# Dealing edges into bins: a chunk's row from steps between bins instead of a mask of closed chunks

### What is the reference?

```python
edge_index = jnp.stack([src, dst])
h = jnp.maximum(_layernorm(x, axis=-1), 0.0)
x = x + _L0_gnn_ref(h, edge_index, ...)        # mean of h[src] by dst, two 128x128 products
h = jnp.maximum(_layernorm(x, axis=-1), 0.0)
x = x + _L1_gnn_ref(h, ..., src, dst, edge_type_8)   # sums of h[src] by dst, weighted by relation
h = jnp.maximum(_layernorm(x, axis=-1), 0.0)
x = x + _L2_gnn_ref(h, edge_attr_16, edge_index, ...) # attention, summed by src
h = jnp.maximum(_layernorm(x, axis=-1), 0.0)
x = x + _L3_gnn_ref(h, src, dst)               # vals = h[dst]; segment_sum(vals, src)
```

### Which lines change?

The row of a chunk was taken from a mask of closed chunks, `begun - beyond`, against a value of each bin (`shift`, in a high and a low part). Now it is taken from `begun` against the step from a bin's value to the next one's (`step`), less the open chunk's value (`less`) by the mask of open chunks. `beyond` and `closed` fall away, and the two comparisons for `left` and `next` become one instruction over both tables. TensorE does four matmuls of one column in each deal where it did two. The ranking stage works out `step` with two more matmuls by a matrix `apart`, in each of its two turns.

```diff
@@ rank_phase, GpSimd's constants @@
+                ch.link(nc.gpsimd.memset(inside[:], 1.0))
+                keep_where(inside[:], ALU.is_ge, 0.0, NB - 1, [[0, 1]], -1)
+
+                ch.link(nc.gpsimd.memset(apart[:], 0.0))
+                keep_where(apart[:], ALU.not_equal, -1.0, 0, [[-1, BINS]])
+                keep_where(apart[:], ALU.not_equal, 1.0, 1, [[-1, BINS]])
@@ rank_phase, VectorE @@
-                    nc.vector.tensor_scalar(tcol[:, 3:4], tint[:, 2:3], 0.0, None, ALU.is_gt)
+                    nc.vector.tensor_scalar(tcol[:, 3:4], tint[:, 2:3], 0.0, None, ALU.is_equal)
...
                     for n in range(2):
-                        nc.vector.tensor_copy(shift[n][:], away[n + 1][:])
-                    nc.vector.memset(first[:, DEALS:], 0.0)
-                    nc.vector.tensor_scalar(first[:, 0:DEALS], filled, 1.0, None, ALU.add)
-                    ch.link(nc.vector.tensor_tensor(opened[:], filled, more[:], ALU.add))
-
-                    nc.vector.tensor_tensor(opened[:, DEALS - 1:], opened[:, DEALS - 1:], tcol[:, 3:4], ALU.add).then_inc(firsts_read, 1)
+                        last = nc.vector.tensor_scalar(less[n][:], away[n + 1][:], inside[:, 0:1], -1.0, ALU.mult, ALU.mult)
+                    last.then_inc(less_ready, 1)
+                    nc.vector.memset(marks[:, 1, DEALS:], 0.0)
+                    nc.vector.tensor_scalar(marks[:, 1, 0:DEALS], filled, 1.0, None, ALU.add)
+                    ch.link(nc.vector.tensor_tensor(marks[:, 0, 1:], filled, more[:], ALU.add))
+
+                    ch.link(nc.vector.tensor_tensor(marks[:, 0, DEALS:], marks[:, 0, DEALS:], tcol[:, 3:4], ALU.mult))
+                    dve.wait_ge(steps_ready, turn + 1)
+                    for n in range(2):
+                        last = nc.vector.tensor_copy(step[n][:], banks[1][0:BINS, 2 + n, 0:DEALS])
+                    last.then_inc(firsts_read, 1)
@@ rank_phase, TensorE @@
+                    pe.wait_ge(less_ready, turn + 1)
+                    for n in range(2):
+                        last = nc.tensor.matmul(banks[1][0:BINS, 2 + n, 0:DEALS], apart[:], (ranks_src if turn else ranks_dst)[4][n][:],
+                                                start=True, stop=True)
+                    last.then_inc(steps_ready, 1)
@@ Dealer.frame @@
-        if k:
-            dve.wait_ge(self.framed, k)
         cols = slice(lo * GC, hi * GC)
-        iota = self.iota[0:BINS, :].unsqueeze(1).to_broadcast([BINS, n, P])
-        of = lambda table, at: table[:, at:at + n].unsqueeze(2).to_broadcast([BINS, n, P])
-        nc.vector.tensor_tensor(self.beyond[:, 0:n, :], iota, of(self.opened, lo), ALU.is_ge).then_inc(self.parted, 1)
-        nc.vector.tensor_tensor(self.begun[:, 0:n, :], iota, of(self.first, lo), ALU.is_ge).then_inc(self.parted, 1)
-        nc.vector.tensor_tensor(self.left[b][:, 0:n, :], iota, of(self.opened, lo), ALU.is_equal)
-        nc.vector.tensor_tensor(self.next[b][:, 0:n, :], iota, of(self.first, lo + 1), ALU.is_equal)
+        iota = self.iota[0:BINS, :]
+        nc.vector.tensor_tensor(self.begun[b][:, 0:n, :], iota.unsqueeze(1).to_broadcast([BINS, n, P]),
+                                self.marks[:, 1, lo:hi].unsqueeze(2).to_broadcast([BINS, n, P]), ALU.is_ge)
+        nc.vector.tensor_tensor(self.marked[b][:, :, 0:n, :], iota.unsqueeze(1).unsqueeze(1).to_broadcast([BINS, 2, n, P]),
+                                self.marks[:, :, lo + 1:hi + 1].unsqueeze(3).to_broadcast([BINS, 2, n, P]), ALU.is_equal).then_inc(self.framed, 1)
 
         dve.wait_ge(self.spread, lo // self.span)
         nc.vector.tensor_tensor(self.in_slot[:, 0:n * GC, :], self.iota[:, 0:K].unsqueeze(1).to_broadcast([P, n * GC, K]),
-                                self.slot[:, cols].unsqueeze(2).to_broadcast([P, n * GC, K]), ALU.is_equal).then_inc(self.parted, 1)
-        dve.wait_ge(self.parted, 3 * (k + 1))
-        nc.vector.tensor_tensor(self.closed[b][:, 0:n, :], self.begun[:, 0:n, :], self.beyond[:, 0:n, :], ALU.subtract).then_inc(self.framed, 1)
+                                self.slot[:, cols].unsqueeze(2).to_broadcast([P, n * GC, K]), ALU.is_equal).then_inc(self.slotted, 1)
@@ Dealer.spread_out, between the one-hots and the filled columns @@
+        dve.wait_ge(self.slotted, lo // GB + 1)
@@ Dealer.tensor @@
-            nc.tensor.matmul(self.moves[:, 0:P], self.left[k][:, i, :], self.next[k][:, i, :], start=True, stop=True).then_inc(self.moved, 1)
+            nc.tensor.matmul(self.moves[:, 0:P], self.marked[k][:, 0, i, :], self.marked[k][:, 1, i, :], start=True, stop=True).then_inc(self.moved, 1)
         if g >= 2:
             pe.wait_ge(self.copied, g - 1)
-        for part in range(2):
-            nc.tensor.matmul(self.sums[b][:, size:size + 1], self.closed[k][:, i, :], self.shift[part][:, g:g + 1],
-                             start=(part == 0), stop=(part == 1))
+        for n in range(2):
+            nc.tensor.matmul(self.sums[b][:, size:size + 1], self.begun[k][:, i, :], self.step[n][:, g:g + 1], start=(n == 0), stop=False)
+        for n in range(2):
+            nc.tensor.matmul(self.sums[b][:, size:size + 1], self.marked[k][:, 0, i, :], self.less[n][:, g:g + 1], start=False, stop=(n == 1))
```

More of the change, by code:

```diff
@@ L147, in ranks_of @@
             return (sb(f"chunk_{name}", [P, EC], F32, where), sb(f"slot_{name}", [P, EC], F32, where),
-                    sb(f"first_{name}", [BINS, DEALS + 1], F32, where), sb(f"open_{name}", [BINS, DEALS], F32, where),
-                    [sb(f"shift_{part}_{name}", [BINS, DEALS], BF16, where) for part in ("high", "low")])
+                    sb(f"marks_{name}", [BINS, 2, DEALS + 1], F32, where),
+                    [sb(f"step_{part}_{name}", [BINS, DEALS], BF16, where) for part in ("high", "low")],
+                    [sb(f"less_{part}_{name}", [BINS, DEALS], BF16, where) for part in ("high", "low")])
         x = sb("x", [P, NB, D])
@@ L236, in rank_phase @@
         real = sb("real", [BINS, 1], BF16)
+        inside, apart = sb("inside", [BINS, 1]), sb("apart", [BINS, BINS], BF16)
         zeros16 = sb("zeros16", [P, CQ], BF16)
@@ L249, in rank_phase @@
         more_ready, first_ready, firsts_read = sem("more_ready"), sem("first_ready"), sem("firsts_read")
+        less_ready, steps_ready = sem("less_ready"), sem("steps_ready")
         reached_ready, blk_ready, blk_used = sem("reached_ready"), sem("blk_ready"), sem("blk_used")
@@ L338, in rank @@
                 def rank(turn, bins_of, ranks, blk):
-                    chunk, slot, first, opened, shift = ranks
+                    chunk, slot, marks, step, less = ranks
                     ch.link(for_pads(lambda r, c: nc.vector.memset(bins_of[r, c], float(NB))))
@@ L587, in __init__ @@
         self.nc, self.carried, self.dt, self.span, self.place, self.trash = nc, carried, dt, span, place, trash
-        self.chunk, self.slot, self.first, self.opened, self.shift = ranks
+        self.chunk, self.slot, self.marks, self.step, self.less = ranks
         self.ints = 0 if dt == BF16 else 1
@@ L609, in __init__ @@
         self.out = [wide(f"out{r}", [K, carried + self.ints]) for r in range(RING)]
-        frame = lambda name: sb(name, [BINS, GB, P], BF16)
-        self.begun, self.beyond = frame("begun"), frame("beyond")
-        self.closed, self.left, self.next = ([frame(f"{name}{b}") for b in range(2)] for name in ("closed", "left", "next"))
+        self.marked = [sb(f"marked{b}", [BINS, 2, GB, P], BF16) for b in range(2)]
+        self.begun = [sb(f"begun{b}", [BINS, GB, P], BF16) for b in range(2)]
         self.rows = sb("rows", [P, RING], I32)
@@ L619, in __init__ @@
         self.in_slot = table[:, P:P + GB * GC * K].rearrange("p (c k) -> p c k", k=K)
-        self.parted, self.framed, self.spread, self.laid = sem("parted"), sem("framed"), sem("spread"), sem("laid")
+        self.slotted, self.framed, self.spread, self.laid = sem("slotted"), sem("framed"), sem("spread"), sem("laid")
         self.moved, self.move_kept = sem("moved"), sem("move_kept")
```

### What did one profiled run look like?

How to read it: one execution, slowest core, us unless ns; L and a number is a source line. 1 busy time by engine, 2 the same in 40 slices (tenths; PEclk the granted TensorE clock), 3 DMA queues, 4 the chain that set the end, 5 groups by cost and what they waited for, 6 DMA issues and landing times. The chain is left out here.

```text
span 10477.7 us, 113938 instructions
## 1 busy us (share of the span) xinstructions
PE 6237.9 (60%) x29806; PEld 4641.6 (44%) x29806; DVE 6590.5 (63%) x14702; ACT 2722.5 (26%) x8866; POOL 7057.1 (67%) x7375
## 2 busy tenths in 40 slices
PE   8844577777777736666666546666666434444443
PEld 2233455555555534444444435555555323333333
DVE  7799877767777746666666556666666743333333
ACT  0033211111111104444444325555555300000000
POOL 0056677777777727777777637777777567777776
PEclk6555688888888857777777779999999855555555
DMA  2000122323232223333333324444444422222224
GB/s 88 0 22 11 40 72 72 74 72 74 72 74 72 69 34 55 55 55 55 55 55 55 39 71 111 111 112 111 111 111 111 77 59 54 54 54 54 54 54 58
DMA packets 1356988, 690.88 MB, mean 66 GB/s; under 512 B 1166676, under 2 KB 1207352, under 8 KB 1355592
## 3 DMA queue, kind: packets, MB, share of 16 engines
q0 software_dynamic: 267936, 604.23, 22.1%
q1 hardware_dynamic: 1088424, 79.52, 7.8%
HBM read 579.32 MB, written 103.90 MB: 65 GB/s over the span
## 5 line engine op out<-in xcount | busy, mean ns | idle before, releaser
L526 POOL DMA_INDIRECT l_rows<-h_tab,l_words x1616 | 1526.6, 945 | 602.8 <-issue 418.3
L1474 POOL DMA_INDIRECT l_kv<-kv_tab,l_words x1616 | 1578.7, 977 | 504.2 <-issue 467.0
L822 POOL DMA_INDIRECT l_rows<-h_tab,l_index x1616 | 1537.8, 952 | 506.6 <-issue 442.8
L1058 POOL DMA_INDIRECT l_rows<-h_tab,l_index x1616 | 1528.6, 946 | 507.4 <-issue 472.3
L572 PE MATMUL l_sums<-l_rows,l_onehot 128*128 128x128 f32 x3232 | 827.3, 437 | 1306.3 <-issue 1105.4
L1206 PE MATMUL l_sums<-l_msg,l_onehot 128*128 128x256 f32 x3232 | 1206.4, 538 | 631.5 <-ACT l_msg L1072 628.8
L572 PEld LDWEIGHTS l_sums<-l_rows,l_onehot 128*128 128x128 f32 x3232 | 720.0, 328 | 1413.6 <-issue 1294.9
L560 DVE TENSOR_TENSOR acc<-acc,l_sums 128x128 f32 x1616 | 464.4, 287 | 1325.4 <-PE l_sums L572 1119.5
L1072 ACT ACTIVATE l_msg<-l_rows,l_weights 128x128 f32<-128x128 f32 x3232 | 987.8, 388 | 1070.0 <-DMA l_rows<-h_tab,l_index 1021.3
L1206 PEld LDWEIGHTS l_sums<-l_msg,l_onehot 128*128 128x128 f32 x3232 | 822.4, 267 | 816.1 <-ACT l_msg L1072 663.0
L1120 DVE TENSOR_TENSOR acc<-acc,l_sums 128x256 f32 x1616 | 679.5, 420 | 684.5 <-PE l_sums L1206 532.9
(11 more groups left out here) (315 smaller groups left out, 10941.0 us busy)
## 6 DMA issues: line engine op xcount, KB each, us to landing
l_rows<-h_tab,l_index POOLq DMA_INDIRECT x3232
l_kv<-kv_tab,l_words POOLq DMA_INDIRECT x1616, 2.8
l_rows<-h_tab,l_words POOLq DMA_INDIRECT x1616, 2.5
l_words<-dealt_src SPq DMA_DIRECT2D x404, 38.0 KB
dealt_src<-h SPq DMA_DIRECT2D x4, 3136.0 KB, 25.2
l_attr<-in_edge_attr SPq DMA_DIRECT2D x44, 272.0 KB, 4.4
h_tab<-h SPq DMA_DIRECT2D x21, 448.0 KB, 3.0
kv_tab<-acc SPq DMA_DIRECT2D x7, 896.0 KB, 4.1
```

What stands on the lines that cost most here:

```text
L526: pool.indirect_dma_start(rows[b][:, j, 0:D], None, table, bass.IndirectOffsetOnAxis(ap=words[k % 3][:, at + j, 0:1], axis=0)).then_inc(ro ...
L822: pool.indirect_dma_start(rows[b][:, j, 0:D], None, table, bass.IndirectOffsetOnAxis(ap=index[q // Q16 % WORDS][:, q % Q16 * H + j, :], ax ...
L1058: pool.indirect_dma_start(rows[b][:, j, :], None, h_tab, bass.IndirectOffsetOnAxis(ap=index[q // Q16 % WORDS][:, q % Q16 * H + j, :], axis ...
L1474: pool.indirect_dma_start(kv[s][:, e, :], None, kv_tab, bass.IndirectOffsetOnAxis(ap=words[s][:, e, 0:1], axis=0)).then_inc(kv_ready[b], 16)
```

### How fast was the old version?

| what | value |
|---|---|
| time, median of 3 runs | 10472.16 us (10468.46 to 10473.6) |
| profiled execution, its own time | 10479.43 us |
| span of its profile | 10477.7 us |
| busy over the span: PE, DVE, ACT, POOL | 6237.9, 6590.5, 2722.5, 7057.1 us |
| DVE busy in 700 to 1190 us (first dealing) | 478.51 of 490 us |
| POOL busy in 1240 to 3720 us (sum with the second dealing) | 1882.10 of 2480 us |

### What did the forecast say?

VectorE was taken to bound the first dealing and GpSimd the second. From 10472 us, 109 us came off the first dealing and 4 us were added, giving about 10367 us, between 10352 and 10392 us.

### Faster or slower?

The kernel now needs 0.99% less time.

The kernel after takes 10365.53 us, the median of 6 runs (10362.84 to 10369.42); the kernel before, on the same chip, 10470.68 us (10458.25 to 10473.6). The ratio is 0.9901, with an interval of 0.9889 to 0.9914: 105 us less. The profiled execution of after took 10351.65 us, with a span of 10349.8 us.

A forecast was written before the change was run, and what follows sets the result against it.

The forecast's parts named there:

- The ranking stage: Ranking stage: a TensorE round trip and two PSUM copies each turn, with five GpSimd constant instructions, add 4 us.
- The sum: First dealing, VectorE sets the pace: 1.11 us less in each of 97.75 groups of four deals, 109 us.
- the double comparison: First dealing, VectorE: the comparison of 1,024 elements should take 1.13 us, as the filled columns do.
- the slot mask without a wait behind it: First dealing, VectorE: the slot mask, no longer followed by a wait, gives back some 0.09 us a group.
- GpSimd as the next limit: First dealing: four scatters take 5.2 us against VectorE's new 5.41; close, but GpSimd does not bind.
- The second dealing: Second dealing: GpSimd is never free, 0.30 us between DMAs is its own step; less VectorE work gains nothing.
- The strongest way to the other side: Second dealing: two added matmuls fall on the path, 135 us more, about 10502 us; slower by over 0.2%: 0.03.

The follow-up runs named there:

- the four other kernels with the change: The kernel after plus: masks again in first dealing, 10458.16 us; in second, 10369.96; two more matmuls a deal, 10374.46; memset before each first-dealing scatter, 10372.0.

### Why was the prediction right?

**The main cause.** The change makes the kernel 105 us faster because VectorE sets the pace of the first dealing and gets 1.12 us less to do for every four deals (6.51 to 5.39 us, 97.75 times, 109 us). With the comparison and the subtraction of the masks done again in that dealing alone, the kernel went from 10365.5 back to 10458.2 us, 93 us of it. The rest of the 1.12 us, 0.19 us a group, is read from the timelines and wasn't isolated.

**The sum.** The prediction took 109 us off the first dealing, from the distances between VectorE's starts and not from the instructions' durations. The scatters of that dealing span 108.1 us less. By parts of a group: the comparison that fell away 0.60 us and the subtraction 0.35, the double comparison in place of two 2 x 0.60 - 1.13 = 0.07, and the slot mask without a wait behind it 0.44 - 0.33 = 0.11, where 0.09 was forecast. With durations instead of distances (0.673 and 0.417 us, and 2 x 0.673 - 1.206) the first three would have come to 1.23 us a group, 120 us.

That the forecast of 10367 us met the measured 10365.5 so closely is partly luck. By the profiles the stages give 110 us less (108.1 and 3.6 less, 1.5 more), the medians 105, and the kernel before moved by 4.2 us between two sets of runs.

The 1.13 us of the double comparison were taken from another instruction with 1,024 elements. It came out with the same duration, 1,206 ns, although its operand has one dimension more; 512 elements take 673 ns, so the other 512 cost 533 ns. The Trainium skill, VectorE: DVE Perf Modes, section "Mode 1× (REGULAR) — the baseline", gives one result per cycle and counts PSUM operands among what runs in this mode (the kernel keeps the table of these comparisons in PSUM), and its section "Specifications" gives a clock of 0.96 GHz. The estimate from both, 512 / 0.96 = 533 ns, is what the trace has.

**GpSimd as the next limit.** The prediction held GpSimd's four scatters of 5.2 us close under VectorE's 5.41. It is a little further off: the 0.997 us of a scatter came from rows in which one of four took longer, beside the subtraction of the masks that the change takes out. After it four steps are 5.1 us against 5.39. A memset ahead of each scatter, which made its step 0.08 us longer, cost 7.6 us in the stage and turned ScalarE's wait for landed scatters from 26 to 241 us. That bears out the order of the two limits. An estimate from the steps is that VectorE could still give about 0.27 us a group here, 26 us, before GpSimd stands in the way.

**The second dealing.** It was expected to give nothing, since GpSimd goes from DMA to DMA in 1.25 to 1.29 us with no wait beyond its own 0.30. With the two mask instructions back in that dealing alone the kernel took 10370.0 us, against 10365.5 without. The same two instructions, done as often, are worth 93 us in one dealing and under 5 in the other (2.3 us by the profiles). They are not worth quite nothing there, and not by way of VectorE's time: where GpSimd is the limit, the subtraction makes a few of its DMAs longer. GpSimd's DMAs of that dealing were busy 1872.0 us before, 1868.3 after and 1870.6 with the two instructions back, and its idle time didn't change. That is where the 3.6 us went by which this dealing got shorter, which the prediction put at nothing.

**The strongest way to the other side**, the added matmuls on TensorE's path in the second dealing for 135 us, did not come about: the second dealing's scatters span 2465.3 us before the change and 2461.7 with it. With two more of them in each deal of both dealings neither dealing grew by more than 0.4 us. The term that was mis-sized is their price: some 0.2 us a deal was forecast in the first dealing and up to 0.173 us each, their duration, in the second. But they start 0.02 to 0.03 us apart, which is about 0.05 us for two. It changed nothing in the sum, since TensorE had time to spare at either price.

**The ranking stage** was put at 4 us more. The first scatter came 1.5 us later (552.2 to 553.7 us; 553.3 to 554.6 in the four other kernels with the change), so this term was too large by 2.5 us. Only the profiles show it; it wasn't isolated.

### What carries over to other kernels?

Price an instruction that is taken out by the distance between starts on its engine, and only in the stages where that engine never waits: the same two instructions were worth 93 us in one stage and next to nothing in the other. Before the gain is booked, add up what the next engine needs for the same unit of work; here it allowed 0.27 us more in 5.39. Work added to an engine with gaps can cost less than its duration: here two short matmuls took 0.05 us of TensorE's time and not 0.32, and a memset between two DMAs 0.08 us and not 0.22. And look at what an engine that isn't the limit does to the one that is: here a subtraction of two masks on VectorE made some of GpSimd's DMAs longer.

### What did the runs show of the hardware?

**A DMA that GpSimd issues just after VectorE began a subtraction of two masks in SBUF takes longer, by as much as it came early.** In before 92 of the first dealing's 391 scatters, nearly one in each group of four, took 1.06 to 1.09 us and the others 0.97; each of the 92 began 0.17 to 0.20 us after the subtraction (905.31 after 905.13, 911.82 after 911.64). VectorE's other instructions in that stage read one operand from PSUM, and beside them scatters kept to 0.97. After the change the longest of the first dealing took 1,007 ns.

With the masks back in the first dealing alone the mean scatter was only 970 ns: there 92 scatters began 0.3 to 0.4 us after the subtraction and took 0.97, and two that began 0.02 to 0.03 us after it took 1.22 and 1.23 us:

```profile
738.34 1.22 POOL L752 DMA_INDIRECT dealt_dst<-dst_out,dst_rows  x1 [0.30 <-issue]
```

Here the subtraction began at 738.32. In the second dealing the longest gather took 1,184 ns in before and 1,211 with the masks back there, and 985 to 987 in the kernels without them. The gathers there fall at all distances: with the masks back, 14 that began 0.04 to 0.28 us after a subtraction took 1,211 ns down to 976 ns, and all but one of them ended 1.25 us after it had begun (the other 1.23). Those that began less than 0.02 us after it, or before it, took 0.94 to 0.99 as ever. The near edge isn't sharp: in before two gathers that began 0.03 and 0.04 us after a subtraction took 0.97, and with the masks back in the first dealing one scatter that began before it took 1.10. An explanation that fits the common end, but that no run tests, is that the DMA is held until a fixed point of the subtraction. The Trainium skill, GPSIMD Engine Reference, section "Specifications", says that GpSimd shares its SBUF interfaces with VectorE and names contention with instructions that have two SBUF inputs; the trace agrees. It costs no time where GpSimd is not the limit, and 2 to 4 us in the second dealing, where it is.

**One-column matmuls overlap.** Those whose weights are 64x128 in bf16 took 0.16 us each, and started 0.02 to 0.03 us apart, at a granted clock of 0.50 (1.2 GHz) throughout the first dealing.

**A memset of 128x128 between two scatters**, 0.22 us long, moved the next scatter by 0.08 us: most of it lies in the 0.30 us that GpSimd left between two DMAs without it.
